# Weighing the values of an attention step in one pass of up to 512 query columns

**Trace summary.** How to read it: one execution, slowest core, us unless ns; L and a number is a source line. 1 busy time by engine, 2 the same in 40 slices (tenths; PEclk the granted TensorE clock), 3 DMA queues, 4 the chain that set the end, 5 groups by cost and what they waited for, 6 DMA issues and landing times.

```text
span 1019.3 us, 15960 instructions
## 1 busy us (share of the span) xinstructions
PE 786.7 (77%) x5993; PEld 298.2 (29%) x5993; DVE 779.0 (76%) x1195; ACT 501.8 (49%) x1062; POOL 259.7 (25%) x168
## 2 busy tenths in 40 slices
PE   0769999899999999999988899956555654664553
PEld 0433333333333333323334555421111211111112
DVE  7576776888787898898641636649999999999973
ACT  1422555666675777787896344633333232332210
POOL 9000000000000000000002210008877776677650
PEclk9965788999997999999999999975677767667775
DMA  3330213002000000000000000000000000000000
GB/s 103 89 98 2 63 31 66 1 2 27 8 1 2 2 2 1 2 2 2 3 1 1 0 1 1 1 0 0 1 1 0 1 10 1 1 11 1 1 10 11
DMA packets 19601, 14.32 MB, mean 14 GB/s; under 512 B 3855, under 2 KB 19396, under 8 KB 19524
## 3 DMA queue, kind: packets, MB, share of 16 engines
q1 hardware_dynamic: 19524, 13.31, 5.7%
HBM read 8.91 MB, written 4.19 MB: 13 GB/s over the span
## 4 chain that ended last, share of the span: by engine, by line
PE 54%; DVE 30%; ACT 8%; issue 5%; POOL 1%; DMA 0%; SPq 0%; POOLq 0%; DVEq 0%; ACTq 0%
PE bank L696 12%; DVE maxcol L1317 10%; PE bank L875 7%; PE bank L673 7%; PE bank L656 6%; DVE arena_v L1533 6%; DVE arena_v L1469 4%; PE bank L900 3%; PE bank L660 3%; PE bank L680 2%; ACT bank L1156 2%; ACT probs L1076 2%; DVE xn L1213 2%; DVE nrm L1213 1%; PE bank L794 1%
## 5 line engine op out<-in xcount | busy, mean ns | idle before, releaser
L1317 DVE TENSOR_REDUCE maxcol<-bank 128x2 f32<-128x1024 f32 (+3 forms) x320 | 329.5, 1061 | 82.3 <-PE bank L660 47.5
L1076 ACT ACTIVATE probs<-bank 128x512 f32<-128x512 f32 (+3 forms) x640 | 301.5, 537 | 129.8 <-PE bank L680 77.0
L875 PE MATMUL bank<-arena_k,sel 32*128 32x512 f32 x512 | 108.1, 903 | 122.9 <-DVE arena_v L1469 122.3
L696 PE MATMUL bank<-probs,arena_v 128*32 128x256 f32 (+3 forms) x2560 | 191.8, 379 | 0.0
L1156 ACT ACTIVATE bank<-bank,neg_ag 128x512 f32<-128x512 f32 x128 | 79.2, 657 | 201.8 <-PE bank L875 201.8
L511 POOL TENSOR_TENSOR arena_v<-arena_v,c_rep 128x1024 f32<-128x1024 f32 x64 | 150.7, 2354 | 54.5 <-DVE arena_v L1533 54.5
L496 POOL TENSOR_TENSOR probs<-probs 128x512 f32<-128x512 f32 x16 | 16.3, 1045 | 559.8 <-ACT probs L1099 559.8
L1533 DVE TENSOR_TENSOR_SCAN arena_v<-bank,carry,arena_v 128x512 f32<-128x512 f32 x128 | 156.7, 1265 | 0.0
L673 PE MATMUL bank<-arena_q,arena_k 51*128 51x512 bf16 (+3 forms) x640 | 132.5, 369 | 7.8 <-ACT probs L1076 7.7
L656 PE MATMUL bank<-arena_k,arena_q 48*128 48x512 bf16 (+3 forms) x640 | 126.4, 376 | 7.5 <-DVE maxcol L1317 5.5
L502 POOL TENSOR_SCALAR arena_v<-arena_v 128x1024 f32<-128x1024 f32 x64 | 66.9, 1045 | 113.1 <-DVE arena_v L1469 108.8
(11 more groups left out here) (201 smaller groups left out, 709.6 us busy)
## 6 DMA issues: line engine op xcount, KB each, us to landing
split_parts<-parts SPq DMA_DIRECT2D x8, 384.0 KB, 3.4
arena_q<-split_parts SPq DMA_DIRECT2D x48, 64.0 KB
arena_k<-split_parts SPq DMA_DIRECT2D x48, 64.0 KB
x<-in_L_attn_x SPq DMA_DIRECT2D x4, 256.0 KB, 3.1
arena_q<-maxT SPq DMA_DIRECT2D x64, 3.0 KB
out_x<-x SPq DMA_DIRECT2D x4, 256.0 KB, 2.3
probs<-in_L_ffn_w_fc SPq DMA_DIRECT2D x1, 256.0 KB
probs<-in_L_ffn_w_proj SPq DMA_DIRECT2D x1, 256.0 KB
```

The source lines that it names most:

```text
L696: ins = mm(pv_ps[32 * n:32 * n + 32, lo:hi], vaug[:, j, 4 * quad + n, :], probs[:, s % 3, n, lo:hi], start=(j == 0 and part == 0), stop=(j ...
L875: return mm(dst, sel[rows, sub, :], src[rows, hf, CW * c:CW * (c + 1)], start=True, stop=True, tile_position=(32 * blk, 0))
L1076: f(probs[:, s_ % 3, n, q0:CW], st_bank[(4 * s_ + n) % 3][:, q0:CW], ACT.Exp, scale=DK ** -0.5).then_inc(exp_done, 1)
L1317: v.tensor_reduce(maxcol[:, w_ % 2, i, 2 * m:2 * m + 2, g], job_banks("piece", gp)[:, :, 0:w], AX.X, ALU.max).then_inc(scores_max, 1)
```

**Timings so far.**

| quantity | value |
|---|---|
| time of three executions | 1012.33, 1015.73, 1021.65 us (median 1015.73) |
| time of the profiled execution | 1020.8 us |
| its span | 1019.3 us |
| 260 to 360 us: PE / DVE / ACT busy, granted clock | 94.35 / 81.22 / 67.87 us of 100, 0.91 |
| 360 to 460 us: PE / DVE / ACT busy, granted clock | 95.47 / 87.77 / 78.16 us of 100, 1.00 |
| weighing, L696: instructions, busy | 2560, 191.8 us |

**Computes.**

```python
Q, K, V = (heads(WQ), heads(WK), heads(WV))          # (1, 16, 2048, 8)
score = jnp.einsum('bhqd,bhkd->bhqk', Q, K) / jnp.sqrt(jnp.asarray(D_K, x.dtype))
score = score + mask                                  # causal
score = score - jnp.max(score, axis=-1, keepdims=True)
score = jnp.exp(score)
score = score / jnp.sum(score, axis=-1, keepdims=True)
out = jnp.einsum('bhqk,bhkd->bhqd', score, V)
out = out.transpose(0, 2, 1, 3).reshape(B, S, E)
return out @ WO
```

**Modification.** All four heads of a step are multiplied over all of the step's queries in one pass, where before the first half of the columns was taken in one half step and the second in the next. The pass stands four half steps after the step that it belongs to, where the second half stood before; the half step before it has no weighing now. ScalarE copies a finished unit out of its bank after the third exponential of the next unit's second step, before it was after the second.

```diff
--- before.py
+++ after.py
@@ -332,12 +332,11 @@
             return slot_banks(job_at[kind, n])
 
 
-        LAG = 3
+        LAG = 4
         step_unit = [(u, j) for u in range(UNITS) for j in range(steps[u])]
         weigh_at = [[] for _ in range(2 * STEPS + LAG + 2)]
         for s_, (u, j) in enumerate(step_unit):
-            weigh_at[2 * s_ + LAG + (j == 0)].append((u, j, 0))
-            weigh_at[2 * s_ + LAG + 1].append((u, j, 1))
+            weigh_at[2 * s_ + LAG].append((u, j))
 
 
 
@@ -680,25 +679,19 @@
                         mm(st_bank[g % 3][:, q0:q0 + P], ident_b[:, :], mask_kq[:, :], start=False,
                            stop=True).then_inc(sT_ps, 1)
 
-            def weigh(u, j, part):
-
+            def weigh(u, j):
 
                 c, quad = unit[u]
                 s = step_base[u] + j
                 q0 = max(0, P * (j - TPC * c))
-                cut = q0 + (CW - q0 + 1) // 2
-                lo, hi = (q0, cut) if part == 0 else (cut, CW)
-                if part == 0:
-                    if j == 0 and u:
-                        pe.wait_ge(pv_taken, u)
-                    pe.wait_ge(exp_done, 4 * (s + 1))
+                if j == 0 and u:
+                    pe.wait_ge(pv_taken, u)
+                pe.wait_ge(exp_done, 4 * (s + 1))
                 for n in range(4):
-                    ins = mm(pv_ps[32 * n:32 * n + 32, lo:hi], vaug[:, j, 4 * quad + n, :],
-                             probs[:, s % 3, n, lo:hi], start=(j == 0 and part == 0),
-                             stop=(j == steps[u] - 1 and part == 1), tile_position=(0, 32 * n),
-                             skip_group_check=True)
-                if part == 1:
-                    ins.then_inc(pv_done, 1)
+                    ins = mm(pv_ps[32 * n:32 * n + 32, q0:CW], vaug[:, j, 4 * quad + n, :],
+                             probs[:, s % 3, n, q0:CW], start=(j == 0), stop=(j == steps[u] - 1),
+                             tile_position=(0, 32 * n), skip_group_check=True)
+                ins.then_inc(pv_done, 1)
 
             def turn_max(v):
 
@@ -746,8 +739,8 @@
                         scores_T(u, j, m)
                         for v, p in half:
                             scores(v, p)
-                        for part in weigh_at[2 * s_ + m]:
-                            weigh(*part)
+                        for step in weigh_at[2 * s_ + m]:
+                            weigh(*step)
                     for v in turn_at[s_]:
                         turn_max(v)
                     if j == 2 and u:
@@ -755,8 +748,8 @@
                     if j == 3 and u and u % QUADS == 0:
                         project_out(u // QUADS - 1)
             for parts_left in weigh_at[2 * STEPS:]:
-                for part in parts_left:
-                    weigh(*part)
+                for step in parts_left:
+                    weigh(*step)
             turn_out(UNITS - 1)
 
 
@@ -1075,7 +1068,7 @@
                             act.wait_ge(pv_done, s_ - 2)
                         f(probs[:, s_ % 3, n, q0:CW], st_bank[(4 * s_ + n) % 3][:, q0:CW],
                           ACT.Exp, scale=DK ** -0.5).then_inc(exp_done, 1)
-                        if n == 1 and j == 1 and u:
+                        if n == 2 and j == 1 and u:
                             take_out(u - 1)
                     for v in turn_at[s_]:
                         take_max(v)
```

**Predicted.** In attention TensorE, ScalarE and VectorE were taken as nearly tied. Full steps +17 us and diagonal steps -5 us sum to +12 us, so 1028 us was predicted, range 1002 to 1044.

**Effect.** New time over old: 1.0242, so slower.

The changed kernel takes 1039.87 us (median of 4 executions, 1036.94 to 1048.46) against 1016.47 us for the kernel before (median of 4, 1012.33 to 1021.65): ratio 1.0242, 95% interval 1.0164 to 1.0319. It is 23 us slower. The two profiled executions, 1020.8 and 1038.65 us, with spans of 1019.3 and 1037.1 us, show 18 of these; the one of before lies above its median.

What follows compares the result with a forecast made beforehand.

Steps and rivals of the forecast that it cites:

- What is saved (0.14 us a step): TensorE's weighing: two halves apart 1.14 us, together 1.00; 0.14 us a step, at most 22 us over 160 steps.
- The regular step (+0.29 us): Attention's regular step: half steps of 1.54 and 0.97 us, together 2.51 us against 2.22, 0.29 us longer.
- How many full steps pay (60 of 96, +17 us): Attention's full steps: 0.29 us counted for 60 of 96, the others having more pieces, waits or slow stretches; +17 us.
- The diagonal steps (-5 us): Attention's 64 diagonal steps: exponentials are short and ScalarE mostly waits for TensorE; about -0.07 us each, -5 us.
- The strongest way to the other side: TensorE paces most attention stretches; half or more of 22 us arrives, about 1002 us; faster by over 1%: 0.22.

**Why the prediction was right in its direction and too small.**

Slower was forecast, with a likeliest time of 1028 us and a range of 1002 to 1044; it is 1039.9 us. The main cause is the one foreseen: a step's whole weighing, about 1.00 us of TensorE, now stands in one of its two half steps, so the half steps are 1.54 and 1.07 us long where they were 1.11 each, and ScalarE idles in the long one and TensorE in the short one. Put back into two passes of 256 columns, but left in the same half step, the kernel took 1045.7 us, and the 105 of the 160 steps that ran at full clock in every kernel compared took 292.2 us, as with one pass (291.8; 271.1 before). So it is where the work stands that costs, and not how it is cut. Of the 20.7 us lost, 11.1 come with the unevenness in either order. The other 9.6 went away when the pass stood one half step earlier and the finished unit was copied out earlier (282.2 us), which the forecast had nothing for.

**What is saved (0.14 us a step).** The forecast took this from two halves apart, 1.14 us, against 1.00 together. Right: eight wide matmuls hold TensorE for 0.99 us, two sets of eight narrow ones in different half steps 2 x 0.57 us. The Trainium skill, "FP8 and Floating Point Precision", section "TensorE Precision Notes", says that true FP32 takes four passes through the array; by that, 512 columns at 2.4 GHz are an estimated 0.85 us, which the measured 0.99 us for all four heads together agrees with if they run side by side and the other 0.14 us go on the start. The total shows nothing of the saving: TensorE's busy time for weighing fell by 34 us, and the kernel still got slower.

**The regular step (+0.29 us).** The forecast had a long half step of 1.54 us and a short one that waits for the first exponential. The mechanism was right, the size too small: it is +0.39 us, 2.61 against 2.22. The long half step is as forecast (1.54 us). The short one was put at 0.97 us, the 0.43 us from the scores to the exponential and 0.54 us for that; it takes 1.07, since the next matmul goes 0.65 us after the exponential has started (496.55 to 497.20). The 0.54 us is the mean over exponentials of four widths; one of 512 columns takes 0.59 us (the median of L1069), which is half of what was missing, and passing the released bank to TensorE, which was left out, is the other 0.06 us. That ScalarE's time is what fills the short half step is shown by cutting it: with exponentials of 128 columns in both kernels the regular step lost 0.07 us (2.22 to 2.29) and not 0.39, and the change cost 10 us and not 23.

**How many full steps pay (60 of 96, +17 us).** The sum came out close: the 96 steps with all queries took 277.1 us before and 293.0 after, +15.9. That is in part luck. At full clock 81 of them lost 19.7 us (213.3 to 233.0), 0.24 us each, and the other 15 got 3.8 us shorter, where the clock differed; the count of 60 isn't confirmed.

**The diagonal steps (-5 us).** The forecast was a gain of 0.07 us on each of the 64 steps with a mask. This step failed. They took 2.7 us more in all, and at full clock 6.3 us more over 47 of them in the later units (118.9 to 125.2). It was argued that exponentials are short there and that ScalarE mostly waits for TensorE, so that TensorE's saving would arrive. But the first of the four still has 512 queries, and there the mask's matmul stands between the score and its exponential. The timeline of the changed kernel shows it in such a step:

```profile
425.84 0.39 PE L672 MATMUL bank<-arena_q,arena_k 51*128 51x512 bf16 x1 [0.25 <-ACT probs L1069]
...
426.15 0.28 PE L679 MATMUL bank<-mask_kq,ident_b 128*128 128x128 bf16 x2
...
426.42 1.09 ACT L1069 ACTIVATE probs<-bank 128x512 f32<-128x512 f32 x2 [0.15 <-PE bank L679]
```

From score to exponential it is 0.58 us and not 0.42, so the way round through ScalarE is longer there, while its work is no smaller. That this is the cause is argued, and it can't be all: with the pass one half step earlier, and the copy of the finished unit earlier, 44 diagonal steps at full clock took 114.3 us, against 118.3 with the change and 113.8 before. By place, the first three diagonal steps of a unit lost 0.16 to 0.21 us each at full clock (2.98 to 3.19, 2.64 to 2.80, 2.44 to 2.65) and only the last, with 128 queries, gained 0.05 us. That the engine which waits longest gets the other's saving was the wrong reading: ScalarE's wait on the mask's matmul grew from 77.0 to 85.1 us, though TensorE had less to do.

**The clock.** It was not in the sum. The steps that weren't at full clock in both kernels took 7.7 us less after the change, and the mean granted clock of attention rose from 0.920 to 0.937. Without it the loss in the traces would have been an estimated 26 us or more and not 18.6. That brought the time some 8 us nearer to the 1028 us forecast, and is luck.

**The strongest way to the other side** was that TensorE sets the pace in most steps and half or more of the 22 us of saving arrives, about 1002 us. It didn't come: though TensorE had less work, its weight loads of the scores waited 172.8 us for ScalarE, which before were 92.7 us.

What stays open: with the pass one half step earlier, and the copy of a finished unit earlier too, the half steps are as uneven, yet about half of the loss was gone over the steps at full clock, and the first fifteen of the sixteen units took 426.5 us, as in the kernel before (426.4; 440.9 with the change), at a somewhat higher clock. Most of it came back in steps away from the copy, which points to the place of the pass; why one half step is the better place isn't known.

**What to carry to other kernels.**

Two engines that hand each other banks through a short ring can be bound by the longest stretch in which one of them is away, not only by their sums. Before work of an in-order engine is gathered into fewer and larger blocks, lay the gathered block beside the ring's depth: time from one hand-over to the next, against the time that the other engine can go on with the banks it holds. Cutting an independent job into halves and putting one into each gap may be worth its second start; here 0.14 us of overhead a step kept two engines busy.

And a case of the new order often stands already in the old trace: the one double pass per unit (the weighing of a unit's first step, which stands in its third) showed the hole of 0.55 us before anything was built.

**What the runs showed that was not expected.**

The cost of unevenness isn't proportional to it. Half of it (384 and 128 columns) cost 2.5 us over 105 steps at full clock, and nothing measurable in the total (ratio 1.0000, 0.9955 to 1.0044); all of it, with the pass in the half step where the 384 columns stood, cost 11.1 us over the same steps, and in the other half step, as the change has it, 20.7 us.

TensorE's granted clock fell to the 1.2 GHz level in the last unit of two of the runs, the one with the pieces moved into the short half step and the one with the pass one half step earlier, and stayed there, though the engine was busy nearly all the time. The stretch from 540 us in the run with the pass one half step earlier:

```profile
540.00:560.00 20.00, 19.12 (x73) 3.01 (x76) 0.00 (x0) 10.87 (x23) 0.00 (x0) 0.50 0.00 1
```

It was busy for 19.12 of 20 us at 0.50. Over the 40 us before that it was busy for 35.25 at a mean of 0.65; the change itself was busy for 35.40 us in the same 40 us at 0.96, and kept the full clock after it. The busy share is high in part because each matmul lasts longer at the low clock. Just before the clock fell, TensorE had pauses in both kernels: at full clock it was busy for 2.92 of 4 us up to 512 us in the run with the earlier pass, and for 2.22 of 4 us up to 528.6 us in the changed kernel, where the clock was back at full by 532 us. The Trainium skill, "TensorE: Matmul & The Clock Gate", section "What's actually happening", has the array at half rate (1.2 GHz) by default, and activity releases it to 2.4 GHz. That the granted clock has these two levels agrees with the rows here; that a busy engine gets the full one back doesn't, at least by the busy time that a profile shows, and the measurement decides. It cost these two kernels some 14 and 17 us (the last unit took 54.9 and 57.8 us, not 41.3), which is most of what a scheduling experiment of this size wants to measure. Why it didn't come back wasn't found. So steps are best compared where the granted clock is full in both kernels.
